# The residual kept in SBUF through four stages, a re-split layer normalisation, and the last experts in 14 packed chunks

## What was changed

The residual stays in SBUF in `xres` for the whole program, and all four gates are loaded and squashed once, in ln0. Attention1 and the two mixtures add their gated result to `xres` where they evacuate it from PSUM (bp1, times its gate, is added to `xres` by GpSimd in q1), and moe1 writes the output itself, so the stage "end" is gone; only attention0 still goes through device memory. The normalisation sums in two parts (4 and 3 tiles), squares on ScalarE with the mean as bias, and normalises tile by tile, for which the transposes wait one by one. In attention0, `OT` and `ores` take the place of tiles that are no longer read. In moe1 the hidden rows of all experts lie end to end in 14 chunks of 128 (11 routed, 3 shared, 32 rows of padding). The routing weight is applied to the hidden rows: the weights, split into three bf16 parts, are transposed, and a product with a 0/1 matrix brings each token's weight to the rows of its expert. All weights are loaded at once, and the down product sums over all 14 chunks in PSUM.

```diff
+def layer_norm(nc, stage, ident, xres, xnT, xrow=None, x_src=None, g_src=None, gates=None, add_src=None, gate=None):
...
+            if loads:
+                from_, to = (x_src, xres) if x_src is not None else (add_src, add)
+                full, rest = token_tiles(from_)
+                sync.dma_start(to[:, 0:4, :], full[:, 0:4, :]).then_inc(x_in[0], 16)
+                sync.dma_start(to[:, 4:NT - 1, :], full[:, 4:NT - 1, :]).then_inc(x_in[1], 16)
+                sync.wait_ge(cleared, 1)
+                sync.dma_start(to[0:TR, NT - 1, :], rest).then_inc(x_in[2], 16)
+            if g is not None:
+                for i, src in enumerate(g_src):
+                    sync.dma_start(g[:, i:i + 1], src.to_broadcast([P, 1])).then_inc(g_in, 16)
 
...
+            for h, (n0, n1) in enumerate(HALVES):
+                act.wait_ge(mean_done, h + 1)
+                for n in range(n0, n1):
+                    if n >= 2:
+                        act.wait_ge(squared, n - 1)
+                    act.activation(junk[:, n % 2, :], xres[:, n, :], ACT.Square, bias=stat[:, 1, n:n + 1],
+                                   accum_out=stat[:, 2, n:n + 1]).then_inc(squared, 1)
+            for h, (n0, n1) in enumerate(HALVES):
+                act.wait_ge(var_done, h + 1)
+                act.activation(stat[:, 3, n0:n1], stat[:, 2, n0:n1], ACT.Sqrt).then_inc(sqrted, 1)
+            if g is not None:
+                act.wait_ge(g_in, 16 * 4)
+                act.activation(gates[:, :], g[:, :], ACT.Tanh)
...
+            for h, (n0, n1) in enumerate(HALVES):
+                at = slice(n0, n1)
+                if loads:
+                    dve.wait_ge(x_in[h], 16)
+                    if h:
+                        dve.wait_ge(x_in[2], 16)
+                if add is not None:
+                    dve.scalar_tensor_tensor(out=xres[:, at, :], in0=add[:, at, :], scalar=gate, in1=xres[:, at, :],
+                                             op0=ALU.mult, op1=ALU.add).then_inc(summed, 1)
+                    dve.wait_ge(summed, h + 1)
+                own(dve.tensor_reduce(stat[:, 0, at], xres[:, at, :], AX.X, ALU.add))
+                dve.tensor_scalar(stat[:, 1, at], stat[:, 0, at], -1.0 / D, None, ALU.mult).then_inc(mean_done, 1)
+            for h, (n0, n1) in enumerate(HALVES):
+                at = slice(n0, n1)
+                dve.wait_ge(mean_done, 2)
+                dve.wait_ge(squared, n1)
+                dve.tensor_scalar(stat[:, 2, at], stat[:, 2, at], 1.0 / D, LN_EPS, ALU.mult, ALU.add).then_inc(var_done, 1)
+                dve.wait_ge(sqrted, h + 1)
+                own(dve.reciprocal(stat[:, 4, at], stat[:, 3, at]))
+                for n in range(n0, n1):
+                    dve.tensor_scalar(y[:, n, :], xres[:, n, :], stat[:, 1, n:n + 1], stat[:, 4, n:n + 1], ALU.add,
+                                      ALU.mult).then_inc(normed, 1)
...
         def _(pe):
+            for j, (h, c) in enumerate(TURNS):
+                for n in range(*HALVES[h]):
                     rows = P if n < NT - 1 else TR
-                    at = (n - n0) * P
+                    at = (n - 4 * h) * P
+                    if c == 0:
+                        pe.wait_ge(normed, n + 1)
...
+            own(dve.tensor_scalar(small[:, 4, :], small[:, 4, :], gate_col, None, ALU.mult))
...
-                dve.tensor_scalar(ans[:, n, :], bank[n % 2][:, 0:D], small[:, 4, n:n + 1], None,
-                                  ALU.mult).then_inc(ans_evac, 1)
+                rows = P if n < NT - 1 else TR
+                dve.scalar_tensor_tensor(out=xres[0:rows, n, :], in0=bank[n % 2][0:rows, 0:D],
+                                         scalar=small[0:rows, 4, n:n + 1], in1=xres[0:rows, n, :],
+                                         op0=ALU.mult, op1=ALU.add).then_inc(ans_evac, 1)
...
+E1, F1, FS1 = 8, 176, 352
+NROUT = E1 * F1 // P
+NCH1 = -(-(E1 * F1 + FS1) // P)
...
+    ORDER = list(range(NROUT, NCH1)) + list(range(NROUT))
+    STEPS = [(c, half) for c in ORDER for half in range(2)]
+    NSH = 2 * (NCH1 - NROUT)
+    TURN_AT = NSH - 2
...
+            for c in ORDER:
+                sync.dma_start(wgu[:, c], Wgu[c]).then_inc(wgu_in[c], 16)
+            sync.dma_start(wd[:, :, :], Wd.rearrange("c p d -> p c d")).then_inc(wd_in, 16)
+            for n in range(NT):
+                sync.wait_ge(o_done, n + 1)
+                sync.dma_start(out[n * P:n * P + rows_of(n), :], res[0:rows_of(n), n, :]).then_inc(stored, 16)
+            sync.wait_ge(stored, 16 * NT)
...
+            for i in range(len(STEPS)):
+                act.wait_ge(g_ready, i + 1)
+                if i >= 2:
+                    act.wait_ge(gu_done, i - 1)
+                act.activation(silu[:, i % 2, :], GB[i % 2][:, 0:TH], ACT.Silu).then_inc(silu_done, 1)
+                if i == TURN_AT:
+                    act.wait_ge(w_turned, 1)
+                    for half in range(2):
+                        at = half * 4 * P
+                        w = min(4 * P, T - at)
+                        act.copy(wT[:, at:at + w], OB[half][0:96, 0:w]).then_inc(wT_done, 1)
...
+            own(dve.tensor_tensor(wtok[:, :, :], prob_, masks[0], ALU.mult))
+            for i, p in enumerate(GROUPS):
+                own(dve.tensor_copy(part[:, i], wtok[:, :, :]))
+                own(dve.tensor_copy(wrow[:, :, p:p + E1], part[:, i]))
+                if i < 2:
+                    own(dve.tensor_tensor(wtok[:, :, :], wtok[:, :, :], part[:, i], ALU.subtract))
+            dve.nop().then_inc(w_split, 1)
...
+            for i, (c, half) in enumerate(STEPS):
+                to = gu[:, c, half * TH:(half + 1) * TH]
+                dve.wait_ge(silu_done, i + 1)
+                dve.wait_ge(u_ready, i + 1)
+                dve.tensor_tensor(to, silu[:, i % 2, :], UB[i % 2][:, 0:TH], ALU.mult).then_inc(gu_done, 1)
+                if i >= NSH:
+                    dve.wait_ge(gu_done, i + 1)
+                    dve.wait_ge(w_ready, i - NSH + 1)
+                    dve.tensor_tensor(to, to, WB[i % 2][:, 0:TH], ALU.mult).then_inc(gw_done, 1)
+            for n in range(NT):
+                rows = rows_of(n)
+                dve.wait_ge(o_ready, n + 1)
+                dve.scalar_tensor_tensor(out=res[0:rows, n, :], in0=OB[n % 2][0:rows, 0:D],
+                                         scalar=gate_col[0:rows, :], in1=xres[0:rows, n, :],
+                                         op0=ALU.mult, op1=ALU.add).then_inc(o_done, 1)
...
+            for i, (c, half) in enumerate(STEPS):
+                if half == 0:
+                    pe.wait_ge(wgu_in[c], 16)
+                for which, to, ready, used in ((0, GB, g_ready, silu_done), (1, UB, u_ready, gu_done)):
+                    if i >= 2:
+                        pe.wait_ge(used, i - 1)
+                    for k in range(DC):
+                        mm = pe.matmul(to[i % 2][:, 0:TH], wgu[:, c, k, which, :], xnT[:, k, half * TH:(half + 1) * TH],
+                                       start=(k == 0), stop=(k == DC - 1))
+                    mm.then_inc(ready, 1)
+                if i == TURN_AT:
+                    pe.wait_ge(w_split, 1)
...
+                        mm = pe.transpose(OB[n // 4][0:96, (n % 4) * P:(n % 4) * P + rows], wrow[0:rows, n, :],
+                                          ident[0:rows, 0:rows])
+                    mm.then_inc(w_turned, 1)
+                if i >= NSH:
+                    if i == NSH:
+                        pe.wait_ge(wT_done, 2)
+                        pe.wait_ge(set_up, 6)
+                    if i >= NSH + 2:
+                        pe.wait_ge(gw_done, i - NSH - 1)
+                    pe.matmul(WB[i % 2][:, 0:TH], owner[:, c * P:(c + 1) * P], wT[:, half * TH:(half + 1) * TH],
+                              start=True, stop=True).then_inc(w_ready, 1)
+            pe.wait_ge(wd_in, 16)
+            pe.wait_ge(gu_done, len(STEPS))
+            pe.wait_ge(gw_done, len(STEPS) - NSH)
+            for n in range(NT):
+                rows = rows_of(n)
+                if n >= 2:
+                    pe.wait_ge(o_done, n - 1)
+                for c in range(NCH1):
+                    mm = pe.matmul(OB[n % 2][0:rows, 0:D], gu[:, c, n * P:n * P + rows], wd[:, c, :],
+                                   start=(c == 0), stop=(c == NCH1 - 1))
+                mm.then_inc(o_ready, 1)
...
+            pool.wait_ge(bp_in, 16)
+            pool.tensor_scalar(bpb[:, :], bpb[:, :], gate_col, None, ALU.mult).then_inc(bp_own, 1)
+            pool.wait_ge(bp_own, 1)
+            pool.tensor_tensor(xres[:, :, :], xres[:, :, :], bpb[:, :].unsqueeze(1).to_broadcast([P, NT, D]), ALU.add)
...
-                dve.tensor_tensor(res[0:rows, n, :], psum[0:rows, 4 + n % 3, 0:D], bpb[0:rows, :],
-                                  ALU.add).then_inc(res_done, 1)
+                dve.scalar_tensor_tensor(out=xres[0:rows, n, :], in0=psum[0:rows, 4 + n % 3, 0:D],
```

(159 more changed lines are left out.)

107 lines of the change are left out of this document (10 added, 97 removed).

## The program it belongs to

```python
x = x + tanh(g_xattn[0]) * L0_xattn(layernorm(x), ctx, ...)
x = x + tanh(g_ffn[0])   * L0_ffn(layernorm(x), ...)
x = x + tanh(g_xattn[1]) * L1_xattn(layernorm(x), ctx, ...)   # ends with  out @ Wp + bp
x = x + tanh(g_ffn[1])   * L1_ffn(layernorm(x), ...)

def L1_ffn(x, Wr, Wg, Wu, Wd, Wsg, Wsu, Wsd):                 # D = 256, F = 176, E = 8, K = 2, FS = 352
    shared_out = einsum('bsf,df->bsd', silu(x @ Wsg.T) * (x @ Wsu.T), Wsd)
    scores = softmax(x @ Wr.T)
    topk_scores, topk_idx = top_k(scores, 2)
    w_full = sum(one_hot(topk_idx, E) * topk_scores[..., None], axis=-2)
    g = silu(einsum('bsd,efd->bsef', x, Wg)); u = einsum('bsd,efd->bsef', x, Wu)
    out_e = einsum('bsef,edf->bsed', g * u, Wd)
    return einsum('bsed,bse->bsd', out_e, w_full) + shared_out
```

## Baseline

| what | before |
|---|---|
| median of 3 runs | 3429.07 us |
| the profiled execution: own time, span | 3422.86 us, 3421.1 us |
| busy: TensorE, VectorE, ScalarE, GpSimd | 79%, 73%, 50%, 47% of the span |
| mean granted TensorE clock | 0.917 of full speed |
| DMA | 287.54 MB, mean 84 GB/s |
| from the start of moe1 (its first load is issued at 3208.09 us) to the end of the span | 213 us |
| TensorE busy from 3240 to 3400 us, granted clock there | 153.43 of 160 us, 1.00 |

### One profiled run, no edit

The page is one execution under the profiler, slowest core; times in us unless marked ns, Lnnn a source line. Parts: engine busy times, 40 slices in busy tenths (PEclk is TensorE's granted clock), DMA queues, the critical chain, the costliest instruction groups (busy, mean ns, idle before and its releaser), DMA issues. The chain is left out here.

```text
span 3421.1 us, 50796 instructions
## 1 busy us (share of the span) xinstructions
PE 2702.3 (79%) x20008; PEld 1719.5 (50%) x20008; DVE 2497.8 (73%) x3331; ACT 1707.5 (50%) x1667; POOL 1600.1 (47%) x702
## 2 busy tenths in 40 slices
PE   6899999999999975959916667676767776676597
PEld 3566666566666643847712444444444444444354
DVE  5466666666666653149977999999999999997332
ACT  2334333343433420115523888888888888887010
POOL 0122323223232230016662888888878888888000
PEclk9899999999999986979956999999999999998798
DMA  3000000000000003224333987887788778876111
GB/s 125 1 18 2 18 2 19 18 2 18 2 19 1 2 0 129 99 95 119 94 97 86 167 164 140 163 157 147 142 153 159 147 141 153 166 139 116 58 32 52
DMA packets 723613, 287.54 MB, mean 84 GB/s; under 512 B 655902, under 2 KB 704574, under 8 KB 722990
## 3 DMA queue, kind: packets, MB, share of 16 engines
q1 hardware_dynamic: 723374, 284.29, 39.3%
HBM read 101.38 MB, written 25.55 MB: 37 GB/s over the span
## 5 line engine op out<-in xcount | busy, mean ns | idle before, releaser
L1692 DVE CUSTOM_DVE_ANT_0 a_sc<-a_banks,a_sq 128x1536 f32<-128x1536 f32 (+1 forms) x800 | 1284.6, 1656 | 19.4 <-PE a_banks L1740 15.8
L1626 POOL TENSOR_SCALAR a_pt<-a_pp 128x3072 bf16<-128x3072 uint8 x400 | 1091.6, 2751 | 243.0 <-DMA a_pp<-a_pi 232.2
L1639 ACT ACTIVATE a_pi<-a_sc,a_nb 128x2888 uint8<-128x2888 f32 x400 | 1076.0, 2691 | 244.1 <-DVE a_nb L1660 238.1
L1740 PE MATMUL a_banks<-a_kb,a_qb 128*128 128x512 f16 (+1 forms) x2304 | 631.8, 385 | 365.2 <-DVE a_mx L1692 351.9
L311 POOL TENSOR_TENSOR a_big<-a_big 128x2400 f32<-128x2400 f32 x32 | 168.4, 5263 | 912.8 <-ACT a_big L671 912.8
L1777 PEld LDWEIGHTS a_banks<-a_vb,a_pt 128*128 128x128 bf16 (+1 forms) x9216 | 367.1, 97 | 219.9 <-POOL a_pt L1626 46.9
L1740 PEld LDWEIGHTS a_banks<-a_kb,a_qb 128*128 128x128 f16 x2304 | 166.5, 99 | 547.0 <-DVE a_mx L1692 426.9
L1777 PE MATMUL a_banks<-a_vb,a_pt 128*128 128x16 bf16 (+1 forms) x9216 | 381.6, 171 | 31.9 <-POOL a_pt L1626 31.7
L396 PE MATMUL a_banks<-a_QT,a_KT 128*128 128x400 f32 (+1 forms) x768 | 277.8, 514 | 0.9
L533 DVE SCALAR_TENSOR_TENSOR a_big<-a_banks,a_krs,a_mt 128x400 f32<-128x400 f32 (+1 forms) x384 | 241.3, 633 | 43.0 <-PE a_banks L396 31.5
L410 PE MATMUL a_banks<-a_big,a_V 128*128 128x400 f32 (+1 forms) x768 | 270.1, 504 | 0.0
(11 more groups left out here) (238 smaller groups left out, 3316.7 us busy)
## 6 DMA issues: line engine op xcount, KB each, us to landing
a_cx<-in_ctxT SPq DMA_DIRECT2D x8, 1444.0 KB, 6.0
a_kb<-k_split SPq DMA_DIRECT2D x16, 722.0 KB, 4.5
a_kl<-k_split SPq DMA_DIRECT2D x16, 722.0 KB, 7.0
kv_ctx<-in_ctxT SPq DMA_DIRECT2D x20, 512.0 KB, 4.6
k_split<-kv_kT SPq DMA_DIRECT2D x80, 128.0 KB, 2.3
m_wi<-in_wi SPq DMA_DIRECT2D x8, 1024.0 KB, 8.5
m_wo<-in_wo SPq DMA_DIRECT2D x8, 1024.0 KB, 10.9
a_pp<-a_pi SPq DMA_TRANSPOSE x400, 3.7
```

The lines of the kernel that those rows point to most:

```text
L1626: pool.tensor_scalar(pt[:, g], pp[:, g].bitcast(U8).rearrange("p b (q s) -> p b s q", s=2), 1.0, 0.0, ALU.mult, ALU.add).then_inc(conv_don ...
L1639: act.activation(pi[:, g, 0:RK], sc[:, (NR * t + g) % NPAIR, :], ACT.Exp, bias=nb[:, t % 2:t % 2 + 1], scale=1.0, accum_out=sums[:, j % 3, ...
L1692: dve.tensor_tensor_reduce(sc[:, (NR * t + g) % NPAIR, UAT[s]:UAT[s] + w], flat[:, s * 3 * BANK:s * 3 * BANK + w], sq[:, column[t]:column[ ...
L1740: mm = pe.matmul(psum[:, b, 0:w], qb[:, par, g, qt * P:(qt + 1) * P], kb[:, par, at:at + w], start=True, stop=True)
```

## Forecast, written ahead of the run

The prediction took TensorE to bound the last experts. It summed savings of 72 us there and 20, 20, 10 and 6 at the normalisations to 128, giving 3302 us, 8 in 10 between 3286 and 3322.

## Timing with the edit

The edit saved 3.8% of the run time.

The changed kernel takes 3297.63 us (median of 4 runs, 3290.12 to 3302.34) against 3429.64 us before (also a median of 4, with one run more than the table of the kernel before); the ratio is 0.9617 with a 95% interval of [0.9598, 0.9635]. That is 132 us less.

What follows compares the result with a forecast made beforehand.

Steps and rivals of the forecast that it cites:

- The last experts are bound by TensorE: Last experts: 10.98 of each expert's 18.07 us are gate and up, 6.43 down product; 14 chunks would take 76.8 and 45 us.
- Work added to the stage hides or is small: Last experts: 22 spreading products about 5 us, seven transposes about 1.5; VectorE about 1.2 us per step against TensorE's 2.7.
- The stage and what follows would take about 141 us instead of 213: Last experts to the program's end: finished, store included, about 141 us after the start near 3208, 72 us less.
- The kept residual removes the store, the stage's reload, the gate and the sum: Normalisations: savings of 6, 10, 20 and 20 us, first to fourth; the old final store, reload and sum lie in the 72.
- A normalisation of about 11 us, and a stage change of about 1, would remain: Third normalisation: about 32 us from attention's last evacuation to the last copies would shrink to these two, 20 us less.
- The forecast's way to a slower kernel: Last experts: 14 late weight loads and steps waiting on VectorE lose over 130 us, ending near 3440; slower had chance 0.01.

## Review

### Why the prediction was right

The forecast was 3302 us, between 3286 and 3322; the median is 3297.63. Its sum was 128 us of saving, and 132 were measured. In the traces the parts that it named came to 127.2 us. So close an agreement is in part luck: the last experts gave 3.7 us more than forecast and the four normalisations 4.5 us less. Point by point:

- *The last experts are bound by TensorE, and 14 chunks of 128 hidden rows instead of 20 of 88 mean fewer instructions of the same length.* Right, and this is one half of the cause. With the new stage cut into 20 chunks of 88 rows and nothing else changed, the kernel took 3349.37 us, 52 more, and the stage itself 189.3 us instead of 137.3. A step is one chunk's gate and up products for 400 tokens, 8 instructions, and a spreading product, a bf16 product that brings each token's routing weight to the hidden rows; it took 2.86 us at either width. An instruction of the down product took 0.217 us with 88 hidden rows and 0.218 with 128. In the gate and up products the hidden rows are the columns of the stationary side, in the down product its rows. The Trainium skill says in "TensorE: Matmul & The Clock Gate", part 2, that a matmul's throughput is set by the columns of the moving operand that stream through the array; the trace agrees in this: 88 or 128 columns or rows of the stationary side took the same time, and one float32 instruction took 0.336 us for 400 streamed columns (2.69 / 8) and 0.218 us for 256. So a stationary side of 88 left 40 of 128 unused at the price of a full one, and the packing fills it.
- *Work added to the stage hides or is small.* Right. The 22 spreading products cost TensorE 0.17 us each (a step of 2.86 us with, 2.69 for its gate and up instructions alone), 4 us in all against 5 forecast, the seven transposes of the weights 0.8 us against 1.5, and VectorE's second product per step stayed hidden: in the steps VectorE was busy for 23.92 of 60 us and TensorE for 59.41, at a granted clock of 1.00.
- *The stage and what follows would take about 141 us instead of 213.* It took 137.3. The terms that were a little too large are the lengths of the instructions: the forecast divided the old runs of 10.98 us by 32 instructions and of 6.43 us by 14 products. At the lengths of the long runs these would be 10.75 and 6.09 us, so each short run carries 0.2 to 0.3 us more, which the division spread over all instructions. In long runs 8 gate and up instructions took 2.69 us, not 2.74, and a down product 0.435, not 0.46.
- *The kept residual removes the store, the stage's reload, the gate and the sum, at each normalisation and at the end.* Right, and this is the other half. With the old experts put back and the residual kept, the kernel took 3359.48 us against 3425.08 for the kernel before beside it: 65.6 us less. Per stretch it saved 5.0, 9.2, 18.7 and 18.6 us at the four normalisations (forecast 6, 10, 20 and 20), and 14.2 us (213.0 less 198.8) at the end of the program. With the old normalisation passes on the kept residual the kernel took 3312.0 us, so of the four normalisations' 51.5 us about 16 are arithmetic and 35 are the round trips. The first normalisation had no round trip to lose; 4.2 of its 5.0 us are arithmetic.
- *A normalisation of about 11 us, and a stage change of about 1, would remain.* This term was mis-sized: at the third normalisation, from the last evacuation to the end of the last copies, it is 13.6 us and not 12 (14.4 to the next stage's first load). The forecast left out a load of ScalarE's function table. Before, the root's table was loaded right behind the gate's tanh, while VectorE was at its first passes. Now the squares come first, so the load of 1.28 us stands between the last square and the first root, with VectorE waiting. With a root of a constant put ahead of the squares, the 13.6 us fell to 12.2 and the 14.4 to 13.0; VectorE still waited 1.32 us for the first root, which stands behind the squares of all seven tiles though it needs those of four. The Trainium skill gives 1283 ns for the load in "ScalarE: Activation LUTs", section "What ACT_TABLE_LOAD costs", and the trace agrees with 1.28 us; it also names a drain of 1380 ns at a switch, which this trace does not show: the load starts 0.01 us after the last square's accumulator is read, the root 0.02 us after the load, and the measurement decides.
- *The forecast's way to a slower kernel, late weights and steps that wait on VectorE, did not come.* The 14 weight loads were issued within 7.3 us, and TensorE sat idle for 1.3 us in the whole run of steps and down products, once, for the last hidden rows.

What the sum left out is 5.5 us in stretches that the change hardly touches: 2.6 in attention0, 0.5 in moe0 and 2.4 in kv1 to attention1. It is not shown to be a gain. Attention0 took 1258.9, 1261.9, 1270.0, 1261.7 and 1266.0 us in the changed kernel and the four experiments, with the same code, and 1261.5 before; such spread is larger than the difference. From kv1 to attention1 all five traces are shorter than the one of before (1667.0 to 1670.6 us against 1672.6); with a single trace of the kernel before, the cause stays open.

The main cause of the 132 us is thus two changes of like size that do not get in each other's way, because the stages run one after another: 62 us from the new last experts, of which 52 are the number of chunks, and 66 us from the residual that stays in SBUF with its shorter normalisations, of which about 50 are the round trips and 16 the arithmetic. (Beside these runs the kernel before took 3425.08 us, so the two add up to 127.5. In the traces they are 61.5 and 65.7 us.) The other 10 us of the new experts, the single accumulation, the early loads and the stores behind each token tile, were not tried apart.

### What to carry to other kernels

Where TensorE bounds a stage, count instructions times streamed columns: stationary tiles that fill 88 of 128 columns or rows cost as much as full ones here, and packing rows of different experts together pays even if a per-row weight must then be spread by an extra product. Where stages run one after another behind barriers, an intermediate that fits in SBUF is worth keeping: where a whole store, stage change, reload and sum went, it was 14 to 15 us of pure chain here. After rearranging work on ScalarE, look for the table load again: it moves with the order of the functions.

### What was not expected of the hardware

- A normalisation whose squares come before the square root carries the 1.28 us table load on its chain (a stretch of 14.4 us, 13.0 with a root put first); the squares needed no load of their own when the root's table was already in.
- The same attention stage, with the same instructions, took between 1258.9 and 1270.0 us in five profiled executions. Differences of a few us in long stages should not be explained from a single pair of traces.
- A bf16 product of 400 columns between float32 ones added 0.17 us to a step, half of the 0.336 that one float32 instruction of the same columns takes (2.69 / 8), and float32 needs two such instructions per product, so four times as much in all.
